# A ViT layer with a two-of-32 mixture of experts: the first pair of experts takes its token rows by one-hot products instead of through DRAM

## What was changed

VectorE builds, for each tile, two one-hot matrices of tokens by the 128 places of unit 0. TensorE multiplies the tile's rows by them and sums all four tiles in bank 0, which gives the transposed rows of unit 0 with no scatter, load or transpose. The products of the first three tiles are put among the gate's stages. The scatter still runs for all units. Twelve idle products before unit 0 become three. On TensorE layer 2 of unit 0 now comes ahead of layer 1 of unit 1; on VectorE the rows of units 0 and 1 and the bias of unit 0 come ahead of the later parts of the list of extra units.

```diff
-WARM_1, WARM_2 = 6, 12
+WARM_1, WARM_2 = 6, 3
...
+        mine = pT[:].rearrange("p t c -> p (t c)")[:, 0:TILES * 2 * P].rearrange("p (t k s) -> p t k s", t=TILES, k=2)
...
-            for u in range(RING):
+            for u in range(1, RING):
                 load_rows(u, u)
...
+            def first_unit(t):
+
+                dve.wait_ge(first_done, t + 1)
+                for k in range(2):
+                    last = dve.tensor_scalar(mine[:, t, k, :], iota_p, slot2[:, 1, t, k:k + 1], slot2[:, 0, t, k:k + 1],
+                                             ALU.subtract, ALU.is_equal)
+                last.then_inc(mine_done, 1)
...
-                                      (ln2_b, 34), (choose, 39), (place, 42)]):
+                                      (ln2_b, 34), (choose, 39), (place, 42), (first_unit, 43)]):
...
             dve.tensor_tensor(gs, lg[:], top[:, :, 0:1].to_broadcast(wide), ALU.subtract).then_inc(gsub, 1)
+            rows_in(0, 0)
...
             incl_ = src
+            dve.wait_ge(s_late, 32)
+            add_bias(0, 0, 0, hb1, bank[3], ta_ps, a1_done)
+            rows_in(1, 1)
...
-            dve.wait_ge(s_late, 32)
-            rows_in(0, 0)
-            rows_in(1, 1)
-            add_bias(0, 0, 0, hb1, bank[3], ta_ps, a1_done)
             rows_in(2, 0)
...
+            def gather(t):
+
+                if t == 0:
+                    pe.wait_ge(st2, TILES)
+                pe.wait_ge(mine_done, t + 1)
+                for k in range(2):
+                    mm(bank[0][:, 0:P], xn2[:, t, 0:D0], mine[:, t, k, :], start=t == 0 and k == 0, stop=True,
+                       skip_group_check=True)
+                    last = mm(bank[0][:, P:2 * P], xn2[:, t, D1:D], mine[:, t, k, :], start=False, stop=True,
+                              skip_group_check=True)
+                if t == TILES - 1:
+                    last.then_inc(x_ps, 1)
+
+            def early_gather(t):
+                if t < TILES - 1:
+                    gather(t)
...
-                                      (xn2_t, 34.5), (gate, 37.5), (rank, 40.5)]):
+                                      (xn2_t, 34.5), (gate, 37.5), (rank, 40.5), (early_gather, 44)]):
...
-                if has(0):
+                if has(0) and not (isinstance(g, int) and g + k == 0):
                     layer_2(*at(0))
...
             keep_warm(WARM_2)
-            rows_t(0, 0, 16)
+            gather(TILES - 1)
             layer_1(0, 0, 0, 16)
+            hidden_t(0, pre1, bank[3], c1_done, ta_ps)
             rows_t(1, 1, 16)
-            hidden_t(0, pre1, bank[3], c1_done, ta_ps)
+            layer_2(0, 0, 16)
             layer_1(1, 1, 1, 16)
             rows_t(2, 2, 16)
```

More of the change, by code:

```diff
@@ L205, in vit_layer @@
         s_pool = sem("s_pool")
+        mine_done = sem("mine_done")
         block = ctx.enter_context(nc.Block())
@@ L677, in _, with rows_in, add_bias, pair_bias @@
                                       (keys, 16), (scores, 19.5), (attend, 27), (ln2_a, 31.5),
-                                      (ln2_b, 34), (choose, 39), (place, 42)]):
+                                      (ln2_b, 34), (choose, 39), (place, 42), (first_unit, 43)]):
                 stage(t)
+            def rows_in(u, b):
+                dve.wait_ge(x_ps, u + 1)
+                dve.tensor_copy(xm[:, b, :], bank[0][:, 64:64 + P])
+                dve.tensor_copy(xt[0:64, b, 0:64], bank[0][0:64, 0:64])
+                dve.tensor_copy(xt[64:P, b, 64:P], bank[0][64:P, P + 64:2 * P]).then_inc(x_done, 1)
+            def add_bias(u, pair, k, out, bank_, ready, done):
+                dve.wait_ge(ready, u + 1)
+                dve.tensor_tensor(out[:].rearrange("p (k s) -> p k s", s=CAP),
+                                  bank_[:].rearrange("p (k s) -> p k s", s=CAP),
+                                  pair_bias(pair, k).to_broadcast([P, 2 * HT, CAP]), ALU.add).then_inc(done, 1)
+            def pair_bias(pair, k):
+                return b12[:, bass.ds(pair, 1), k, :].rearrange("p u k -> p (u k)").unsqueeze(2)
             wide, both = [P, TILES, E], [P, TILES, 2, E]
             dve.tensor_tensor(gs, lg[:], top[:, :, 0:1].to_broadcast(wide), ALU.subtract).then_inc(gsub, 1)
+            rows_in(0, 0)
             dve.wait_ge(rank_ps, TILES + 1)
@@ L726, in _ @@
             dve.tensor_tensor(spill_sl[:], plain, away, ALU.add).then_inc(xlist_done, 1)
[L728 to L741, removed]
             def bottle(u, pair):
@@ L1049, in rows_t @@
             def rows_t(u, s, arrived):
-                pe.wait_ge(s_xs[s], arrived)
+                pe.wait_ge(s_xs[s], arrived - 16 if s == 0 else arrived)
                 pe.wait_ge(x_done, u)
```

## The program it belongs to

```python
h = patchify(x) @ tok_W.T + tok_b                      # 512 tokens x 192, f32
h = h + attention(layernorm(h))                        # 12 heads of 16, rope, causal, 64 tokens a sequence
xt = layernorm(h)
scores = softmax(xt @ gate_w.T)                        # 32 experts
topk_w, topk_idx = top_k(scores, 2); topk_w /= topk_w.sum(-1)
t = gelu(einsum('nd,edh->enh', xt, W1) + b1)           # 192 -> 512
t = gelu(einsum('enh,ehg->eng', t, W2) + b2)           # 512 -> 512
z = einsum('eng,egb->enb', t, W3) + b3                 # 512 -> 64
out_all = einsum('enb,ebo->eno', z, Wl) + bl           # 64 -> 192
h = h + (take(out_all, topk_idx) * topk_w).sum()
```

## Where the time went without the edit

| what | value |
|---|---|
| times of three runs | 232.34, 236.57, 236.82 us |
| span of the profiled execution (the page has no other time of it) | 231.1 us |
| TensorE busy over the span | 207.7 us, 90% |
| VectorE busy over the span | 115.7 us, 50% |
| TensorE busy, 76 to 180 us | all of it |
| granted TensorE clock, 50 to 58, 58 to 62, 62 to 66, 66 to 72 us | 0.79, 0.50, 0.64, 1.00 |
| TensorE without work in the last units | 4.90 us of "issue", 181.98 to 186.88 us |
| layer 2 of units 0, 1 and 2 begins | 75.83, 82.79, 89.68 us |
| six 128x128 comparisons on VectorE (L804) | 1.62 us |
| one bias addition of 128x512 (L736), one gelu (L503) | 0.69, 0.63 us |

### Profiler output for the unedited kernel

The page is one execution under the profiler, slowest core; times in us unless marked ns, Lnnn a source line. Parts: engine busy times, 40 slices in busy tenths (PEclk is TensorE's granted clock), DMA queues, the critical chain, the costliest instruction groups (busy, mean ns, idle before and its releaser), DMA issues.

```text
span 231.1 us, 3812 instructions
## 1 busy us (share of the span) xinstructions
PE 207.7 (90%) x1320; PEld 122.6 (53%) x1320; DVE 115.7 (50%) x359; ACT 70.1 (30%) x150; POOL 41.4 (18%) x65
## 2 busy tenths in 40 slices
PE   8689997995677999999999999999999469999992
PEld 7668553673662345556655555664554224545492
DVE  0236998578773724233413433356865702344264
ACT  2114776541004233322422332243342203333200
POOL 8225210045736710000000000000000000047100
PEclk9999999997589999999999999999999959999999
DMA  5999999991233889899999999999998902032002
GB/s 184 306 414 415 395 400 421 438 361 59 70 97 97 267 368 401 318 407 439 410 411 435 402 397 432 432 411 425 437 417 329 390 0 69 13 99 63 26 0 72
DMA packets 18928, 66.60 MB, mean 288 GB/s; under 512 B 2179, under 2 KB 11169, under 8 KB 16734
## 3 DMA queue, kind: packets, MB, share of 16 engines
q1 hardware_dynamic: 17758, 64.96, 71.9%
q0 software_dynamic: 1152, 1.40, 2.1%
HBM read 60.93 MB, written 6.39 MB: 291 GB/s over the span
## 4 chain that ended last, share of the span: by engine, by line
PE 70%; DVE 10%; issue 8%; DMA 6%; POOL 2%; SPq 2%; ACT 1%; DVEq 0%; POOLq 0%
PE bank L1079 27%; PE bank L1063 8%; PE bank L1061 7%; PE bank L1069 7%; PE bank L1090 6%; DMA xp<-in_xp 4%; PE bank L1096 3%; PE bank L907 2%; DVE prob L839 1%; POOL slots_d L390 1%; DMA slots_d<-xn,first_sl 1%; PE bank L1131 1%; PE bank L963 1%; PE bank L1052 1%; DVE rsin L591 1%
## 5 line engine op out<-in xcount | busy, mean ns | idle before, releaser
L1079 PE MATMUL bank<-ring,xp 128*64 128x512 f32 x272 | 66.7, 614 | 5.1 <-issue 5.1
L1079 PEld LDWEIGHTS bank<-ring,xp 128*64 128x64 f32 x272 | 26.8, 140 | 31.5 <-issue 24.0
L736 DVE TENSOR_TENSOR xp<-bank,biases 128x512 f32<-128x512 f32 x34 | 23.4, 691 | 33.0 <-PE bank L1069 32.3
L414 POOL DMA_INDIRECT qk_area<-results_d,sl x8 | 8.1, 1008 | 125.2 <-DMA results_d<-wt 123.1
L753 DVE COPY wt<-bank 128x192 f32<-128x192 f32 x17 | 6.1, 358 | 47.0 <-PE bank L1096 45.8
L499 ACT ACTIVATE xp<-bank 128x512 f32<-128x512 f32 x17 | 10.2, 598 | 61.1 <-PE bank L1079 61.1
L1069 PEld LDWEIGHTS bank<-cst,xp 128*128 128x128 f32 x136 | 16.6, 141 | 11.0 <-issue 9.5
L1069 PE MATMUL bank<-cst,xp 128*128 128x128 f32 x136 | 20.5, 274 | 0.6 <-ACT xp L495 0.5
L1063 PE MATMUL bank<-ring,xt 128*128 128x512 f32 x34 | 19.1, 644 | 0.0
L1061 PE MATMUL bank<-ring,wt 128*64 128x512 f32 x34 | 18.2, 618 | 0.8 <-DVE xt L732 0.8
L1062 PE MATMUL bank<-ring,wt 128*64 128x512 f32 x34 | 18.2, 618 | 0.0
(11 more groups left out here) (195 smaller groups left out, 300.0 us busy)
## 6 DMA issues: line engine op xcount, KB each, us to landing
ring<-in_experts SPq DMA_DIRECT2D x17, 2048.0 KB, 10.2
ring<-in_experts SPq DMA_DIRECT2D x17, 768.0 KB, 10.5
ring<-in_experts SPq DMA_DIRECT2D x17, 352.0 KB, 5.8
slots_d<-blank SPq DMA_DIRECT2D x2, 1536.0 KB, 22.9
kx<-slots_d SPq DMA_DIRECT2D x17, 96.0 KB, 8.2
xp<-in_xp SPq DMA_DIRECT2D x4, 384.0 KB, 8.2
results_d<-wt SPq DMA_DIRECT2D x13, 96.0 KB, 5.2
wt<-in_wt SPq DMA_DIRECT2D x1, 576.0 KB, 4.2
```

Of the source, the lines that this page charges most:

```text
L736: dve.tensor_tensor(out[:].rearrange("p (k s) -> p k s", s=CAP), bank_[:].rearrange("p (k s) -> p k s", s=CAP), pair_bias(pair, k).to_broa ...
L1079: last = mm(bank[2][q, :], h1T[:, k, q], ring[:, s, c:c + HID], start=k == 0, stop=k == HT - 1)
```

## Forecast, written ahead of the run

TensorE, always busy from 76 to 180 us, was taken as the bound, so the start of that stretch counts. Unit 0's 3.4 us gain was lost behind the softmax weights, leaving +0.7 us; 236.5 us was predicted, range 231.5 to 239.5.

## On the chip

The edit cost 0.74% of the run time.

The changed kernel took 235.31 us, the median of twelve runs (232.84 to 236.99), against 233.62 us for twelve runs of the kernel before (232.11 to 236.82). The ratio is 1.0074, with a 95% interval of 1.0038 to 1.0111: slower by 0.7%, some 1.7 us. The profiled execution of the changed kernel took 235.61 us with a span of 233.8 us, 2.7 us more than the span before. (The median of 236.57 us that stands ahead of the prediction was of three runs, and lay near the top of what the twelve show. Runs in which the core was disturbed are left out of the ratio.)

A forecast was written before the change was run, and what follows sets the result against it.

The forecast's parts named there:

- Unit 0 starts 3.4 us earlier, near 66.7 us: Layer 1 of unit 0, freed of the DRAM trip, was to start near 66.7 us instead of 70.1.
- The comparisons: In the gate's stage, two comparisons per tile were to cost about 0.27 us each, 1.62 us for six.
- the last places: Known at 62.0 us before; comparisons and early products were to delay the gate's tiles by about 0.8 us.
- Layer 2 of unit 0 from 71.6 us, the rows of unit 2 out at 78.3, softmax weights to 82.1, layer 2 of unit 1 near 83.5: The chain past unit 0 was to lose the gain: layer 2 of unit 1 near 83.5 us against 82.79 before.
- TensorE waits some 3 us ahead of that layer 2: TensorE was to stand idle some 3 us before layer 2 of unit 1.
- The wait may let the clock fall: From layer 2 of unit 1, 6 us of work at half speed, 242.5 us; slower by over 2% had chance 0.06.
- the likeliest sum: Later start of layer 2 of unit 1, then the same work as before: +0.7 us.
- The predicted time, 236.5 us: Whole kernel: 236.5 us, range 231.5 to 239.5, with chance 0.80 of being within 2% of before.
- a quicker gathering of the rows: Gathering a microsecond or two quicker than assumed would turn the sum of +0.7 us into -0.5 to -1.

## Looking back

### Why the prediction missed the small loss

The main cause (a unit is two experts; four layers are worked for each): layer 2 of unit 1, from which on TensorE has work all the time, was delayed from 82.79 to 83.52 us, although unit 0 starts 3.37 us earlier, because the change puts layer 2 of unit 0 ahead of layer 1 of unit 1 on TensorE. The rows of unit 2 then come out late, so that VectorE's 3.6 us of softmax weights, which follow those rows and precede the bias of unit 1, end late too, and TensorE waits 2.01 us ahead of layer 2 of unit 1. In all TensorE waits 4.59 us between layer 1 of unit 0 and that layer 2, against 0.47 before: 4.12 us lost against 3.37 gained. Behind the 2.01 us the granted clock fell to half, and layer 2 took 5.35 instead of 3.58 us. With layer 1 of unit 1 put back ahead of layer 2 of unit 0 on TensorE, and nothing else changed, layer 2 of unit 1 began at 81.08 us at full clock, and the kernel took 231.17 us and 0.9948 of the time before (0.9903 to 0.9993), while the whole change took 1.0074 (1.0038 to 1.0111), and 1.0119 (1.0082 to 1.0156) when measured again. TensorE's waits came to 2.56 us in that kernel. So 2.03 us of the 4.12, and the fall of the clock, go with the order on TensorE. The other 2.1 us stayed; the largest wait in it, 1.23 us, is for the rows of unit 1, which VectorE now copies behind the bias of unit 0. No run put the order on VectorE back.

- *Unit 0 starts 3.4 us earlier, near 66.7 us.* Right: 66.77 us. The comparisons cost 0.30 us each instead of 0.27, and the last places came 1.01 us later, 0.8 forecast. The closeness is in part luck: of the six traces of kernels with the one-hot products five have 66.27 to 66.77 us and one 68.22, as the clock stayed at half longer there.
- *Layer 2 of unit 0 from 71.6 us, the rows of unit 2 out at 78.3, softmax weights to 82.1, layer 2 of unit 1 near 83.5.* Right: 71.89, 78.37, 81.99 and 83.52 us. That it was the softmax weights which held layer 2 of unit 1 was shown by moving one bias addition ahead of them: that layer 2 then began at 81.26 us at full clock, and the ratio was 0.9966 instead of 1.0074. This took away the wait of 2.01 us. The waits of 0.69, 1.42 and 0.47 us stayed, so only half of the 4.12 us is lost in VectorE's queue behind the softmax weights. The Trainium skill, "TensorE: Matmul & The Clock Gate", in the section on the array's architectural detail, calls the queues of ScalarE and VectorE "strict FIFO"; the trace agrees, as the bias ran at 82.02 us although its input was ready at 78.79.
- *TensorE waits some 3 us ahead of that layer 2.* Its direction was right, its size too large: the waits of TensorE from layer 1 of unit 0 on were 0.69, 1.42, 0.47 and then 2.01 us, the last one right ahead of layer 2 of unit 1, so 2.48 us since the layer 2 of unit 0.
- *The wait may let the clock fall, with 6 us more, as the strongest way to a slower end.* This is the step that failed: the fall was put at nothing in the likeliest sum and kept as a rare case. It was there in both traces of the changed kernel, and it cost 1.7 to 1.8 us, since full speed was back by 88 us. With the wait filled by five idle products (matmuls whose result nothing uses), and nothing else changed, layer 2 took 3.65 instead of 5.35 us, and the ratio on one chip went from 1.0119 (1.0082 to 1.0156) to 1.0044 (1.0011 to 1.0077). The sum should have been 0.7 + 1.8 = 2.5 us, as the trace has it; the two ratios say 1.7 and 2.8 us.
- *The predicted time, 236.5 us.* The sum said 0.7 us more, but the number given was level with the median of three runs; a quicker gathering of the rows was allowed for, and it did not come. Even without the clock a small loss, not no change, followed from the sum, and the kernel with the wait filled shows that part by itself: 1.0044 of the time before. Twelve runs put the kernel before at 233.62 us, so the measured 235.31 us lies inside the range of 231.5 to 239.5, but as a change it is a loss beyond its interval, and none was forecast. That the number itself lies only 1.2 us from the measured time is luck, as it started from a time of the kernel before that was 3 us too high.

### What to carry to other kernels

When a chain's head is made faster, follow the in-order queue of every helping engine, and every wait of the busy one, up to the next point at which the bottleneck has full work: a block of side work of 3.6 to 3.8 us that was hidden before turned into the path here. A changed order on the busy engine is a change of its own and is worth a run without it; here layer 2 of unit 1 ended at 88.87 us with the new order and at 84.73 with the old one, 4.1 us apart, of which 0.5 us is an earlier start of unit 0, and that is still more than the 3.4 us that the one-hot products gained. When a sum ends with TensorE waiting, price the clock with the wait, from a stretch of the same trace that shows the clock low.

### What the runs showed of the hardware that was not expected

- A wait of 2.01 us ahead of layer 2 of unit 1, after earlier pauses of 1.42 and 0.47 us, was followed by a clock of 1.2 GHz, in both traces of the changed kernel; a wait of 0.64 us at the same place was not. The last wait is not the whole story: one of 1.42 us ahead of layer 2 of unit 0 left the clock at 2.4 GHz in the changed kernel, where 0.75 and 0.69 us went before it, and was followed by 1.2 GHz without the one-hot products, where 1.78, 0.75 and 0.69 us went before it. Idle products that took 1.79 us of the wait ahead of layer 2 of unit 1 prevented the fall. They give back nothing of the wait itself: layer 2 begins at 83.23 us with them and at 83.43 without.
- In the traces of all the kernels TensorE stands still for 4.9 to 6.5 us between 179 and 194 us, waiting for nothing that the profile shows, and the layer 2 at that place runs at half clock in part. In the kernel before the stretch from 180.76 to 192.63 us, 11.87 us, holds what takes 3.6 us elsewhere; in the changed kernel it is 183.26 to 195.36, 12.10 us. It moved with the rest and so has no part in the outcome but for 0.2 us. In the other traces it is 11.5 to 12.9 us, so it blurs small differences: it was 12.14 us in the second trace of the changed kernel and 12.93 with the wait filled, which took back 0.8 of the 1.9 us won by then. Its cause was not tried. The chain of waits of the changed kernel there:

```profile
183.26 6.42 issue
189.68 5.68 PE bank L1106 x16
```
